# A twelve-layer decoder kernel whose local layers, scan, ternary, two-way and attention stages are rewritten

### Which function is being tuned?

```python
x = _layernorm(x + _L0_attn_ref(x, ...))        # 16 heads of 64, causal, keys and values from a latent
x = _layernorm(x + _L0_xattn_ref(x, ctx, ...))  # two-way attention, heads of 128, then a sigmoid gate
x = _layernorm(x + _L0_ffn_ref(x, ...))         # two local layers (window 64, 8 heads of 64, rotary, gated GELU)
x = _layernorm(x + _L1_attn_ref(x, ...))        # state-space scan: 256 channels x 16 states
x = _layernorm(x + _L1_xattn_ref(x, ctx, ...))  # 16 heads of 8 (also L2 cross, L3 banded)
x = _layernorm(x + _L1_ffn_ref(x, ...))         # ternary weights, 8-bit activations, 3-tap convolution
...                                             # L2: four-token attention, cross attention, experts
x = _layernorm(x + _L3_xattn_ref(x, ctx, mask, ...))  # 16 heads of 64, masked
x = _layernorm(x + _L3_ffn_ref(x, ...))         # experts

# two-way attention, its end
g = sigmoid([out_c, out_s] @ Wg.T + bg);  out = g * out_c + (1 - g) * out_s

# the scan, one step of 256, per batch entry
h = exp(dt * A) * h + dt * B * u;  y = sum_n(h * C)
# the ternary layer, its first half
h = silu(conv3(quantised(x) @ ternary(w1).T) + conv_b)
```

### What does the change do?

The local layers become one class: both depths and all four entries are eight units written out without a loop, and in each of eleven turns four units are in work, each in another phase (projection; attention; residual and norm; gated part). Their scores take 64 rows per head in place of zero-padded 128.

The scan stage is written out over 64 steps. B and C go to DRAM once per entry and come back spread over all partitions by DMA into a ring of four slots; the convolution is folded into four matmuls with weights made once; the decay and the state stand in PSUM; the skip term is a diagonal matmul. GpSimd makes the product with B and most of the step-size chain.

The ternary stage folds its convolution into three matmuls, rounds its weights during the scan stage, and keeps the second layer's ternary weights undivided (in bf16, with the scale applied at the end).

The 64-wide attention puts two heads side by side on 64 rows each, with query and key copies on ScalarE and one mask matmul per head. The 8-wide attention lets the scores of one pair of heads and the key-side scores of another share the array on four row groups.

The two-way attention multiplies its gate weights into the value weights, leaves the attention weights undivided until the output, and is led in during the previous norm. More layer ends handle the first six tiles early, and bf16 matmuls on a zero tile are put at layer ends and stage starts. Expert and four-token stages keep their code.

```diff
...
+def keep_warm(c, pe, bank, n):
+    for _ in range(n):
+        pe.matmul(c.PS[:, bank, :], c.IDB[:, :], c.blank[:, :], start=True, stop=True, skip_group_check=True)
...
+        if self.lead:
+            self.lead.lead_scalar(a)
+        if self.turned:
...
     def tensor(self, pe):
-        if not self.last:
+        if self.turned:
+            if self.lead:
+                self.lead.lead_tensor(pe)
+            else:
+                keep_warm(self.c, pe, self.spare, 5 if len(self.groups) == 2 else 14)
             self.transposes(pe, len(self.groups) - 1)
+            keep_warm(self.c, pe, 3, 4)
+        elif not self.last:
+            keep_warm(self.c, pe, self.spare, 34)
 
     def gpsimd(self, g):
...
+        def keys_queries(j, bank):
+            b, p = divmod(j, 8)
+            cols = slice(b * S, (b + 1) * S)
+            pe.matmul(PS[:, bank, 0:256], self.wk[:, p * P:(p + 1) * P], src[:, cols], start=True, stop=True,
+                      skip_group_check=True)
+            pe.matmul(PS[:, bank, 256:512], self.wq[:, p * P:(p + 1) * P], c.XT[:, cols], start=True, stop=True,
+                      skip_group_check=True).then_inc(self.kq_done.sem, 1)
...
+        def scores(i):
+            b, p = divmod(i, 8)
+            if i >= 2:
+                pe.wait_ge(self.e_done.sem, self.e_done.at(0, i - 1))
+            if self.mask is not None and p == 0:
+                pe.wait_ge(self.mask_ready.sem, self.mask_ready.at(0, b + 1))
+            if self.causal is not None and i == 0:
+                pe.wait_ge(self.causal_ready.sem, self.causal_ready.at(0, 1))
+            bank = i % 2 * 2
+            for r in range(2):
+                pe.matmul(PS[:, bank + r, 0:self.w], c.IDB[:, :], self.MB[:, b % self.masks, 0:self.w], start=True, stop=False,
+                          skip_group_check=True)
+            pe.wait_ge(self.kq_ev.sem, self.kq_ev.at(0, i + 1))
+            for col, t, n in self.spans:
+                for r in range(2):
+                    rows = slice(64 * r, 64 * r + 64)
+                    ins = pe.matmul(PS[:, bank + r, col:col + n], self.QT[rows, p, t * P:(t + 1) * P],
+                                    self.KT[rows, p, 0:n], start=False, stop=True, skip_group_check=True)
+            ins.then_inc(self.s_done.sem, 1)
...
+        def block(k, j):
+            if k is not None:
+                if k:
+                    pe.wait_ge(self.e_done.sem, self.e_done.at(0, 2 * k - 1))
+                if k == 0:
+                    pe.wait_ge(self.q_ev.sem, self.q_ev.at(0, 3))
+                if k % 2 == 0:
+                    pe.wait_ge(self.qm_ready.sem, self.qm_ready.at(0, k // 2 + 1))
+                masks(3 + 2 * k % 3, 3 + (2 * k + 1) % 3)
+            if j is not None:
+                pe.wait_ge(self.mx_done.sem, self.mx_done.at(0, 2 * j - 1))
+                masks(2 * j % 3, (2 * j + 1) % 3)
+                pe.wait_ge(self.kq_ready.sem, self.kq_ready.at(0, j // 2))
+            for t in range(2):
+                if k is not None:
+                    by_key(2 * k, t)
+                    ins = by_key(2 * k + 1, t)
+                    if t == 1:
+                        ins.then_inc(self.st_done.sem, 1)
+                if j is not None:
+                    score(2 * j, 2 * j % 3, t)
+                    ins = score(2 * j + 1, (2 * j + 1) % 3, t)
+                    if t == 1:
+                        ins.then_inc(self.s_done.sem, 1)
 
...
+        def up(b, f):
+            if f == 0:
+                pe.wait_ge(self.xt_ev.sem, self.xt_ev.at(0, b + 1))
+            if b:
+                pe.wait_ge(self.sl_ready.sem, self.sl_ready.at(0, 4 * (b - 1) + f + 1))
+            for k in range(3):
+                ins = pe.matmul(PS[:, f, 0:256], self.WK[:, k, f * P:(f + 1) * P], self.xqt[:, b, k:k + 256],
+                                start=(k == 0), stop=(k == 2))
+            ins.then_inc(self.h_done.sem, 1)
...
-        def convolve(it, d, f):
-            v.wait_ge(self.h_ev.sem, self.h_ev.at(it, f + 1, d))
-            h, cv = self.hp[:, f, :], self.cv[:, f, :]
-            link(v.scalar_tensor_tensor(cv, h[:, 0:256], self.cw[:, f, 0:1], cv, ALU.mult, ALU.add))
-            v.scalar_tensor_tensor(cv, h[:, 2:258], self.cw[:, f, 2:3], cv, ALU.mult, ALU.add)\
-                .then_inc(self.cv_ready.sem, 1)
...
+    def lead_tensor(self, pe):
+        c, PS = self.c, self.c.PS
+        c.wait_weights(pe, self)
+        for i in range(2):
+            pe.matmul(PS[:, 4, i * P:(i + 1) * P], self.wvt[:, i, :], self.wg[:, i, :], start=True, stop=True)
+        pe.matmul(PS[:, 4, 256:384], self.bvc[:, 0:1].to_broadcast([P, P]), self.wg[:, 0, :], start=True, stop=False,
+                  skip_group_check=True)
+        pe.matmul(PS[:, 4, 256:384], self.bg.to_broadcast([P, P]), c.ident, start=False, stop=True, skip_group_check=True)
+        pe.matmul(PS[:, 4, 384:512], self.bvc[:, 1:2].to_broadcast([P, P]), self.wg[:, 1, :], start=True, stop=True,
+                  skip_group_check=True).then_inc(self.fold_done.sem, 1)
+        self.projections(pe, 0, True, 2)
+        pe.wait_ge(self.x_ready.sem, self.x_ready.at(0, 1 if self.led else 2))
+        self.projections(pe, 0, False, 5)
...
+        values_of(0)
+        scores(0)
+        queries_keys(1)
+        values_of(1)
+        for b in range(B):
+            turns(b)
+            if b + 1 < B:
+                scores(b + 1)
+            else:
+                keep_warm(c, pe, 4, 4)
+            if b + 2 < B:
+                queries_keys(b + 2)
+            outputs(b)
+            if b + 2 < B:
+                values_of(b + 2)
+        self.end.transposes(pe, 0)
+        keep_warm(c, pe, 4, 8)
...
+        def mixed(b):
+            r = self.ri[b % 2]
+            v.wait_ge(self.b_ready.sem, self.b_ready.at(b, 1))
+            v.wait_ge(self.o_done.sem, self.o_done.at(b, 2))
+            for lo, op in ((P, ALU.add), (0, ALU.subtract)):
+                for t in range(2):
+                    ins = v.scalar_tensor_tensor(self.DG[:, t, lo:lo + P], PS[:, 6, t * 256 + lo:t * 256 + lo + P],
+                                                 r[:, 0, t:t + 1], self.BG[:, t, lo:lo + P], ALU.mult, op)
+            ins.then_inc(self.d_ready.sem, 1)
...
+        def add(g):
+            b, n = divmod(g, self.N)
+            if b and n == 0:
+                pe.wait_ge(self.y_ready.sem, self.y_ready.at(0, b))
+            pe.wait_ge(self.hc_ready.sem, self.hc_ready.at(0, g + 1))
+            pe.matmul(PS[:, 6, :], c.ident, self.hC[:, g % 3, :], start=(n == 0), stop=(n == self.N - 1),
+                      skip_group_check=True).then_inc(self.acc_done.sem, 1)
+            if n == 0:
+                for j in range(2):
+                    pe.matmul(PS[:, 6, j * 256:j * 256 + 256], self.Ddiag[:, j, :],
+                              self.u[:, b % 2, j * 256:j * 256 + 256], start=False, stop=False, skip_group_check=True)
+
...
+        def decays(g):
+            b, n = divmod(g, self.N)
+            if n == 0:
+                a.wait_ge(self.chain_step.sem, self.chain_step.at(0, 5 * b + 4))
+            if g >= 4:
+                a.wait_ge(self.sc_ready.sem, self.sc_ready.at(0, g - 3))
+            for j in range(2):
+                ins = a.activation(self.decay(g)[:, j * 256 + 1:j * 256 + 256],
+                                   self.dt[:, b % 2, j * 256 + 1:j * 256 + 256], ACT.Exp,
+                                   scale=self.A[:, j * 16 + n:j * 16 + n + 1])
+            ins.then_inc(self.da_ready.sem, 1)
...
+        def scan(g):
+            v.wait_ge(self.da_ready.sem, self.da_ready.at(0, g + 1))
+            v.wait_ge(self.db_ready.sem, self.db_ready.at(0, g + 1))
+            if g:
+                v.wait_ge(self.hc_ready.sem, self.hc_ready.at(0, g))
...
+            v.tensor_tensor_scan(self.state(g), self.decay(g), self.dB[:, g % 4, :], 0.0,
+                                 ALU.mult, ALU.add).then_inc(self.sc_ready.sem, 1)
...
+        def outputs(g):
+            v.wait_ge(self.sc_ready.sem, self.sc_ready.at(0, g + 1))
+            if g >= 3:
+                v.wait_ge(self.acc_done.sem, self.acc_done.at(0, g - 2))
+            v.tensor_tensor(two(self.hC[:, g % 3, :]), two(self.state(g)), self.spread(g, 1), ALU.mult)\
+                .then_inc(self.hc_ready.sem, 1)
...
+        def product(k):
+            b, slot = k // self.N, self.bc_in[k // 2 % self.RING]
+            if k % self.N == 0:
+                g.wait_ge(self.chain_step.sem, self.chain_step.at(0, 5 * b + 5))
+            if k % 2 == 0:
+                g.wait_ge(slot.sem, slot.at(k // 2 // self.RING, 16))
+            if k >= 4:
+                g.wait_ge(self.sc_ready.sem, self.sc_ready.at(0, k - 3))
+            g.tensor_tensor(two(self.dB[:, k % 4, :]), two(self.dtu[:, b % 2, :]), self.spread(k, 0), ALU.mult)\
+                .then_inc(self.db_ready.sem, 1)
...
+    def sync(self, sp):
+        for k in range(self.G // 2):
```

(148 more changed lines are left out.)

2917 lines of the change are left out of this document (1360 added, 1557 removed).

### Where does the old version spend its time?

The page is one execution under the profiler, slowest core; times in us unless marked ns, Lnnn a source line. Parts: engine busy times, 40 slices in busy tenths (PEclk is TensorE's granted clock), DMA queues, the critical chain, the costliest instruction groups (busy, mean ns, idle before and its releaser), DMA issues.

```text
span 1777.2 us, 25689 instructions
## 1 busy us (share of the span) xinstructions
PE 1413.7 (80%) x8754; PEld 927.9 (52%) x8754; DVE 1127.5 (63%) x2663; ACT 694.9 (39%) x1857; POOL 412.5 (23%) x375
## 2 busy tenths in 40 slices
PE   7999757777677556765695637989899899989997
PEld 5777644445455422222463525655566666666664
DVE  5667566665676568888666776655555766653433
ACT  3444323454444345445254502532233444432222
POOL 2333003332332034346610024200100333320000
PEclk9999878998889757657898868999999999999999
DMA  8000000000000310000000000000000000000000
GB/s 329 1 1 1 1 0 1 0 0 1 1 0 0 134 57 1 0 0 0 1 2 1 0 1 1 2 1 0 0 1 2 1 1 1 1 1 1 1 0 12
DMA packets 4201, 24.75 MB, mean 14 GB/s; under 512 B 1168, under 2 KB 3216, under 8 KB 3472
## 3 DMA queue, kind: packets, MB, share of 16 engines
q1 hardware_dynamic: 4112, 23.59, 3.3%
HBM read 23.06 MB, written 0.52 MB: 13 GB/s over the span
## 4 chain that ended last, share of the span: by engine, by line
PE 38%; issue 29%; DVE 16%; POOL 10%; ACT 6%; DVEq 0%; POOLq 0%; DMA 0%; ACTq 0%; SPq 0%
POOL arena L751 6%; PE PS L1236 5%; PE PS L870 5%; PE PS L1221 4%; PE PS L1222 4%; PE PS L845 3%; ACT arena L984 3%; DVE arena L2257 2%; POOL arena L2885 2%; POOL arena L2872 1%; PE PS L834 1%; DVE arena L2248 1%; DVE arena L2204 1%; PE PS L1225 1%; PE PS L2051 1%
## 5 line engine op out<-in xcount | busy, mean ns | idle before, releaser
L563 ACT ACTIVATE arena<-PS,arena 128x256 f32<-128x256 f32 (+1 forms) x256 | 112.3, 443 | 176.5 <-DVE arena L661 102.4
L751 POOL TENSOR_TENSOR arena<-arena 128x384 f32<-128x384 f32 (+1 forms) x128 | 119.7, 935 | 244.5 <-DVE arena L671 130.1
L387 PE MATMUL PS<-arena 128*128 128x256 f32 (+1 forms) x512 | 135.3, 367 | 8.3 <-DVE arena L632 4.3
L984 ACT ACTIVATE arena<-PS 128x1024 f32<-128x1024 f32 (+1 forms) x96 | 86.4, 900 | 128.0 <-PE PS L870 128.0
L1325 DVE TENSOR_TENSOR arena<-arena,PS 128x512 f32<-128x512 f32 x82 | 56.4, 688 | 116.8 <-ACT arena L1258 116.7
L2313 POOL TENSOR_TENSOR arena<-arena 128x512 f32<-128x512 f32 x64 | 103.9, 1644 | 90.2 <-DVE arena L2248 36.0
L1056 DVE TENSOR_REDUCE arena<-PS 128x4 f32<-128x1024 f32 (+1 forms) x96 | 98.2, 1065 | 27.3 <-PE PS L845 27.3
L1258 ACT ACTIVATE arena<-PS 128x512 f32<-128x512 f32 x82 | 49.0, 597 | 167.4 <-PE PS L1222 167.4
L2248 DVE TENSOR_TENSOR_SCAN arena<-arena 128x512 f32<-128x512 f32 x64 | 94.0, 1473 | 21.4 <-ACT arena L2146 14.0
L387 PEld LDWEIGHTS PS<-arena 128*128 128x128 f32 x512 | 82.1, 190 | 42.7 <-issue 20.3
L870 PE MATMUL PS<-arena 32*128 32x256 f32 (+1 forms) x768 | 93.7, 361 | 7.1 <-ACT arena L984 3.5
(11 more groups left out here) (414 smaller groups left out, 3260.1 us busy)
## 6 DMA issues: line engine op xcount, KB each, us to landing
w_last<-in_last SPq DMA_DIRECT2D x1, 8260.0 KB, 22.8
w_rest<-in_rest SPq DMA_DIRECT2D x1, 5898.5 KB, 35.9
w_last<-in_first SPq DMA_DIRECT2D x1, 4532.5 KB, 21.1
w_last<-in_first SPq DMA_DIRECT2D x1, 2176.0 KB, 10.1
X<-in_x SPq DMA_DIRECT2D x1, 512.0 KB, 4.4
CT<-in_ctxT SPq DMA_DIRECT2D x1, 512.0 KB, 10.8
out<-X SPq DMA_DIRECT2D x1, 512.0 KB, 3.2
w_consts<-in_consts SPq DMA_DIRECT2D x1, 373.0 KB, 3.1
```

Source lines behind the costliest of these rows:

```text
L387: ins = pe.matmul(PS[:, h % 2, col:col + n], self.QZ[:, h, t * P:(t + 1) * P], keys[:, 0:n], start=True, stop=not masked, skip_group_check ...
L563: ins = a.activation(self.Pr[:, h % 4, col:col + n], PS[:, h % 2, col:col + n], ACT.Exp, bias=self.nm[:, h, t:t + 1], scale=1.0, accum_out ...
L751: g.tensor_tensor(p, p, self.ri[:, h, 0:n].unsqueeze(2).to_broadcast([P, n, w // n]), ALU.mult)\
L984: a.activation(self.PT[:, k:k + 2, :], PS[:, 4:6, 0:2 * n], ACT.Exp).then_inc(self.e_done.sem, 1)
```

### How long did it take before?

| what | value |
|---|---|
| measured time, median of 3 runs | 1788.19 us |
| lowest and highest run | 1778.16 and 1812.83 us |
| profiled execution, its own time | 1779.04 us |
| span of the profiled execution | 1777.2 us |
| busy: TensorE matmul, VectorE | 1413.7 us (80%), 1127.5 us (63%) |
| busy: ScalarE, GpSimd | 694.9 us (39%), 412.5 us (23%) |
| granted TensorE clock, mean | 0.886 |

### What was predicted before the run?

Stages run one after another, so gains add; in the local layers each unit's chain, no full engine, sets the time. The terms sum to minus 256, taken as 240 off 1788: 1548 us, range 1470 to 1635.

### Faster or slower?

Run time went down by 14.1%.

The changed kernel took 1532.33 us (median of 4 runs, 1528.19 to 1533.48) beside 1800.51 us of the kernel before (4 runs, 1778.16 to 1817.52). The ratio is 0.8589, with a 95% interval of 0.854 to 0.8638: 14% faster. Some runs of the kernel before were disturbed, and the ratio leaves them out.

A forecast was written before the change was run, and what follows sets the result against it.

The forecast's parts named there:

- The scan stage: Scan stage: 256 us to 195, minus 60; convolution and much of the step-size chain leave VectorE, 64 steps with handoffs 155.
- The local layers: Local layers: 345 us to 265, minus 80; eleven written-out turns near TensorE's 235, plus 30 for filling and emptying.
- Two-way and ternary stages: Two-way and ternary stages: 73 and 71 us to about 50 and 43 by overlap, folding and early weights, minus 51.
- The 64-wide attentions: Both 64-wide attentions: two heads side by side halve 135.3 us of score matmuls, ScalarE's copies off the path, minus 50.
- The 8-wide stages: 8-wide stages: credited 15 us in all, without a row.
- The opposite case: Scan step stretches from 4.0 to 6.5 us, plus 160; local layers stay at 345; total about 1832; chance of slower 0.02.
- The sum: Whole kernel: stage gains add to minus 256; with new handoffs not all hidden, 240 taken off 1788.

### Why was the prediction right in direction and close in size, and where its terms were wrong?

**The main cause.** The kernel became 251 us shorter by span, and two stages give 149 of it: the scan stage 84.6 (254.5 to 169.9) and the local layers 64.1 (350.5 to 286.4). In the scan stage two things are shown to carry a part. The convolution left VectorE: put back, it costs 28 us (1560.41 instead of 1532.33). And the decay stands in PSUM, so that VectorE's scan reads one tile of SBUF instead of two and no longer keeps GpSimd waiting, or waits for it: with the decay alone put back into SBUF the kernel took 1556.18 us, 24 more. With the state in SBUF as well it took 1593.72 us, 61 more, all in that stage; but then the multiply with C reads two tiles of SBUF, which it did not do in the kernel before. Which changes carry the rest of the 84.6 us no run shows. In the local layers it is the order, with four units in work at once: with the same code in turns that overlap less, even less than in the kernel before, that stage took 404.0 us instead of 286.4.

**The scan stage** was forecast 60 us shorter, by the convolution and the step-size chain leaving VectorE, and by 64 steps whose scan and multiply cost what they cost before, 1.473 + 0.659 us, with handoffs 155 us. It became 84.6 shorter. The direction and the convolution's part were right; the step that failed is the carried-over duration. The scan's 1.473 was a mean over scans of 1.21 to 2.22 us, some of which had waited for GpSimd; in PSUM all take 1.20 to 1.23, GpSimd's product went from 1.644 to 1.268, and a step is 2.09 us with its handoff. From the first scan to the end of the last it is 138 us where 155 were forecast, and the scans' shorter duration is 15.6 of these 17; the ends took 32 us instead of 40. What gave it away beforehand is that range, almost a factor of two for one instruction of one size, and that every scan over 1.3 us ran beside an instruction of GpSimd. Three runs name the cause. Both tiles in SBUF: scan 2.07 us at the median, product 1.71, step 2.93. Only the decay in SBUF: product 2.18 at the median, 24 us on the kernel. Both in SBUF, but 60 of GpSimd's 64 products left out: scan 1.225 again, and 1544.14 us for the kernel. The Trainium skill, page "SBUF — State Buffer", section "Who interferes with whom", says that a VectorE instruction with two SBUF inputs contends with a GpSimd instruction that reads SBUF, that one with at most one SBUF input does not (outside the engine's 2-port modes), and that the order of issue decides who blocks. The runs agree: the scan takes 2.07 us with two tiles of SBUF, 1.23 with one, 1.225 with two and GpSimd silent. The loser changes with what starts first: where the product started 0.78 us before the scan, the scan took 2.08 us; where it started 0.17 us after it, the product took 2.19 and the scan 1.30.

The other part of this term, the convolution, was sound in kind: put back on VectorE it costs 28 us, more than VectorE's 3.8 us per entry, since it also delays the step-size chain at every entry's start. The trace tells the same of VectorE, here the window of the stage and the convolution in the kernel before:

```profile
612.50:867.00 254.50, 153.60 (x386) 59.95 (x384) 208.60 (x296) 118.49 (x253) 112.84 (x71) 0.68 0.06 26
```

```profile
L2204 DVE SCALAR_TENSOR_TENSOR arena<-arena,w_rest 128x256 f32<-128x256 f32 x24 | 24.5, 1020 | 0.2
...
L2202 DVE TENSOR_SCALAR arena<-arena,w_rest 128x256 f32<-128x256 f32 x8 | 6.2, 770 | 4.1 <-ACT arena L2111 4.1
```

VectorE was busy for 208.6 of 254.5 us and is now for 150.0 of 169.9. Of the 58.6 us that it lost, 30.7 are the convolution and 15.3 the shorter scans (94.0 to 78.7); some 12 us of step-size chain and 11 of splitting B and C left VectorE too, and some smaller work came to it. Its idle time fell by 26. The costs of undoing one thing in the kernel after are not shares of the 84.6 to be added up, as the kernel before differed in more than these.

**The local layers** were forecast at 265 us, 80 shorter, on the claim that eleven overlapped turns bring the stage near its busiest engine, TensorE at 235. Overlap was the mechanism, but 265 was too good: TensorE was busy for 223.6 us and the stage took 286.4, so 63 us stood where 30 had been put for filling and emptying. A full turn takes 32 us with TensorE busy for 26 at full clock. The chain of waits shows the rest, here the end of one such turn in the kernel after (start, duration, engine and line):

```profile
409.65 0.45 PE PS L2456 x2
...
410.61 1.28 ACT L2635
...
412.17 1.25 ACT arena L2573 x7
...
414.11 0.68 DVE arena L2690
414.79 0.33 DVE arena L2691
415.12 0.33 DVE arena L2692
415.45 0.40 DVE arena L2762
...
415.90 1.60 PE PS L2465 x12
```

From 410.10 to 415.90 no TensorE work is on the chain: it goes through ScalarE's table load and exponentials (L2635, L2573), then through VectorE's rotary products (L2690 to L2692) before the gated product (L2762) for which TensorE's next matmuls wait. In this stretch TensorE is idle for 2.0 us, and in an earlier one like it (389.42 to 396.94) for 3.1, together 5.1 of the 6.1 us in the turn. On this chain one unit's step stands behind another's; the busiest engine is the bound of such a pipeline, and not what it reached. That this order could be improved was not tried.

**Two-way and ternary stages** were forecast 51 us shorter together and became 41 shorter (50.2 and 50.3). The ternary stage had been put at 43, and the gain in it was overestimated.

**The 64-wide attentions** were forecast 50 us shorter, as half the 135.3 us of score matmuls; 43.5 came. The score matmuls did halve, to 65.9. But the busy times of TensorE's groups overlap each other, so less of them comes off the stage: in the causal stage of the kernel before they add up to some 228 us, and TensorE was busy for 172.1 of 192.6. There the score matmuls lost 31 us and the mask's 12, while TensorE's busy time fell by 10, to 162.1 of 176.7.

The views of that stage by line, before and after; a score matmul takes as long as before (347 and 350 ns), but two now run side by side:

```profile
L387 PE MATMUL PS<-arena 128*128 128x128 f32 (+1 forms) x256 | 60.8, 347 | 2.9 <-ACT arena L542 1.6 <-ACT arena L563 1.2
...
L390 PE MATMUL PS<-CMB,IDB 128*128 128x128 bf16 x128 | 28.0, 219 | 0.0
```

```profile
L330 PE MATMUL PS<-arena 64*128 64x128 f32 (+1 forms) x256 | 29.6, 350 | 0.0
...
L324 PE MATMUL PS<-arena,IDB 128*128 128x384 bf16 x64 | 15.8, 328 | 0.0
```

**The 8-wide stages**, credited with 15 us without a row, gave 17.4 in three stages (6.1, 3.6 and 7.7).

**The opposite case**, B and C through DRAM and GpSimd's products stretching a step to 6.5 us, for a total near 1832, did not come. A transfer of 512 KB landed 4.8 us after its issue at the median, GpSimd's products waited 1.5 us for transfers in all, and a step took 2.09 us. The danger in it, GpSimd beside a busy VectorE, was real: with decay and state in SBUF it costs 61 us. PSUM took it away.

**The sum.** The terms came out at -64 for -80 (local), -85 for -60 (scan), -41 for -51 (two-way and ternary), -43.5 for -50 and -17.4 for -15. Errors of both signs cancelled; that the total of -240 met the -251 of the spans is in part luck. Keeping TensorE's clock up was a small part: without the zero-tile matmuls the mean granted clock was 0.928 instead of 0.949 and the kernel took 1539.55 us, 7 more. The rest of the clock's rise from 0.886 before is most likely a consequence of TensorE waiting less; what it is worth by itself no run shows.

### What carries over to other kernels?

When the least and the greatest duration of one instruction of one size lie far apart, do not carry its mean into the changed kernel: find what it waits for, and look at where its inputs lie. Where VectorE and GpSimd work side by side, put one of VectorE's two inputs in PSUM if a bank is free; without changing an operation, here that was worth 24 us of 1532 for the scan alone and 61 for the scan and the multiply together. For a pipeline of several units, forecast the turn from the chain of waits inside it and not from the busiest engine, and do not take a group's busy time as time that can be saved where other groups overlap it.

### What did the hardware show that was not expected?

- Beside GpSimd, a scan of 128x512 with two tiles of SBUF took 2.07 us instead of 1.23 where it was the one that waited, and GpSimd's product of the same size 1.71 to 2.18 instead of 1.27. Which of the two waits longer changed with what VectorE ran just before: with the multiply reading one tile of SBUF it was the product (2.18, the scan 1.29), with two it was the scan (2.07, the product 1.71).
- The transfers that spread B and C over all partitions moved 102 GB/s during the scan stage, and the scan stayed between 1.20 and 1.23 us: they cost VectorE nothing that shows.
- A lower granted clock cost nothing in two stages and something in others: the ternary stage took 50.4 us at 0.90 and 50.2 us at 0.81, the two-way stage 50.2 us at 0.97 and at 0.92, but the 8-wide cross attention 91.3 us at 0.98 and 94.3 at 0.93.
